# Attention loop skewed over whole head/batch pairs, two homes for each pair's buffers, x parts and mask rows kept in HBM

### Which function is being tuned?

```python
q = einsum('bsd,ed->bse', x, Wq).reshape(8, 128, 32, 128); k, v = ...  # 8 heads each
q = rope(rmsnorm(q, q_norm_w), pos); k = rope(rmsnorm(k, k_norm_w), pos)
k_all = concatenate([k_cache[block_table].reshape(8, 512, 8, 128), k], 1)   # v_all likewise
scores = einsum('bqhd,bkhd->bhqk', q, repeat(k_all, 4)) * SCALE
scores = where(valid, scores, -1e30)          # cached keys from cache_seqlens[b] on are masked
o = einsum('bhqk,bkhd->bqhd', softmax(scores), repeat(v_all, 4))
x = x + einsum('bse,de->bsd', o, Wo)
```

### What does the change do?

- KV, S, K and Q parts (KTP, QTP), X, mask and the small statistics get two halves, used by even and odd pairs.
- The step is skewed: step i scores pair i, projects pair i+1 (and the first half of q of pair i+2), transposes probabilities and multiplies with V for pair i-1, and projects the output of pair i-2. Four steps are unrolled at either end.
- The gather of pair i+1 in step i now waits for the transpose and split of pair i-1, not of pair i.
- Scores use one PSUM tensor instead of two in turn. Probabilities are transposed through two PSUM banks instead of five.
- Layer 1 splits its transposed output once and stores both parts in HBM; the loop loads them (512 KB a pair) instead of splitting x again on VectorE and GpSimd for each pair. One compact set of mask rows is stored in HBM, and each pair's is loaded and broadcast.
- The two additions of rope (`rope_sums`) and the small variance addition move from VectorE to GpSimd.
- Layer 3's adapters are gathered after the last pair instead of ahead of the loop.

```diff
-def gather(pool, v, j):
-
-    pool.tensor_copy(v["rows"][:, :], v["key_rows"][:, bass.ds(j * KCT, KCT)]).then_inc(v["rows_copied"], 1)
+def gather(pool, v, j, half):
+
+    pool.tensor_copy(v["rows"][:, half, :], v["key_rows"][:, bass.ds(j * KCT, KCT)]).then_inc(v["rows_copied"], 1)
     wait_apart(pool, v["rows_copied"], j + 1, v["passed"])
     for t in range(KCT):
-        pool.indirect_dma_start(v["KV"][:, t, :], None, v["kv_cache"],
-                                bass.IndirectOffsetOnAxis(ap=v["rows"][:, t:t + 1], axis=0))\
-            .then_inc(v["kv_loaded"], 16)
+        pool.indirect_dma_start(v["KV"][:, half, t, :], None, v["kv_cache"],
+                                bass.IndirectOffsetOnAxis(ap=v["rows"][:, half, t:t + 1], axis=0))\
+            .then_inc(v["kv_loaded"][half], 16)
 
 
...
+            def store_xT(k, u, b):
+                sp.wait_ge(yT_split, k + 1)
+                sp.dma_start(v["x_parts"][bass.ds(b, 1), :, :, :].rearrange("a p c d -> (a p) c d"), f32(yT_parts[u]))\
+                    .then_inc(v["x_stored"][u], 16)
+
+            def step(k, u, b):
+                load_piece(k, u, b)
+                if exists(k - 1):
+                    store_xT(k - 1, 1 - u, batch_before(u, b))
+
...
-                over_batches(sp, load_piece)
+                for u in range(2):
+                    sp.sem_inc(v["x_stored"][u], 16)
+                sp.wait_ge(mask_made, 1)
+                sp.dma_start(v["mask_rows"], v["mask"][0:B, 0, 0:L]).then_inc(v["mask_stored"], 16)
+                over_batches(sp, step)
+                store_xT(B - 1, 1, B - 1)
 
...
-                gather(pool, v, 0)
-                load_last_adapters(pool, v)
+                gather(pool, v, 0, 0)
+                gather(pool, v, 1, 1)
...
                 act.wait_ge(y_done, k + 1)
                 act.activation(row(b), y[u], ACT.Copy).then_inc(y_kept, 1)
                 act.wait_ge(yT_done, k + 1)
-                act.activation(xTr[:, bass.ds(b, 1), :, :].rearrange("p a c t -> p (a c t)"), SP[u][:, DM:2 * DM],
-                               ACT.Copy).then_inc(yT_kept, 1)
...
+                if exists(k - 2):
+                    act.wait_ge(v["x_stored"][u], 16 * (k // 2) + 16)
+                act.activation(yT_parts[u][:, 0, :], SP[u][:, DM:2 * DM], ACT.Copy).then_inc(yT_high, 1)
 
             def step(k, u, b):
                 high_low(k, u)
@@ -753,28 +786,29 @@
                     dve.wait_ge(x_copied, k + 1)
                 dve.tensor_tensor(y[u], SP[u][:, 0:DM], xo[u] if last_layer else xs[u], ALU.add).then_inc(y_done, 1)
 
+            def low_yT(k, u):
+                dve.wait_ge(yT_high, k + 1)
+                dve.tensor_tensor(yT_parts[u][:, 1, :], SP[u][:, DM:2 * DM], f32(yT_parts[u][:, 0, :]), ALU.subtract)\
+                    .then_inc(yT_split, 1)
...
+class Step:
+
+
+    def __init__(self, m, c):
+        self.m, self.c = m, c
+        self.fixed = isinstance(m, int)
+        self.n = 2 * m + c
...
+def over_steps(eng, body):
+
+
+    for n in range(-2, PEELED):
+        body(Step(0, n))
+    with eng.Fori(PEELED // 2, (N_IT - PEELED) // 2) as m:
+        for c in range(2):
+            body(Step(m, c))
+    for n in range(N_IT - PEELED, N_IT + 2):
+        body(Step(0, n))
+
...
-    pT_banks = [PP[0][:, :], PP[1][:, :], SP[1][:, 0:512], MB[:, :], SP[1][:, 512:1024]]
-
-    P_parts = [(PH[:, t % 3, :], PL[:, t % 3, :]) for t in range(KT - 1)] + [(OH[:, :], OL[:, :])]
-    q_bank = PP[1][:, :]
-    qT_bank, k_bank = SP[0][:, 0:512], SP[1][:, 512:1024]
-    kv_bank = SP[0][:, 512:512 + 2 * D]
+
+    score_bank = SP[0][:, :]
+    q_bank, turn_bank = SP[1][:, 0:512], SP[1][:, 512:1024]
+    pT_banks = [PP[0][:, :], PP[1][:, :]]
+    kv_bank = MB[:, 0:2 * D]
     halves = lambda t: t.rearrange("p (a n) -> p a n", a=2)
     AHEAD = NPIECE + 1
-
...
+            def load_x(j):
+                ge(sp, q_proj, j.n - 1)
+                ge(sp, kv_proj, j.n - 1)
+                sp.dma_start(X[:, j.half, :, :].bitcast(FP32),
+                             v["x_parts"][bass.ds(j.batch, 1), :, :, :].rearrange("a p c d -> (a p) c d"))\
+                    .then_inc(x_loaded[j.half], 16)
+
             def load_mask(j):
-                sp.dma_start(mask[:, 0:L], mask_all[:, bass.ds(j % B, 1), :].rearrange("p a n -> p (a n)"))\
-                    .then_inc(mask_loaded, 16)
-
-            def loads(i):
-                ge(sp, w_split, i + 1)
-                load_piece(i + AHEAD)
-                ge(sp, masked, REP * i + REP)
-                load_mask(i + 1)
-
+                ge(sp, masked, REP * (j.n - 1))
+                sp.dma_start(mask[:, j.half, 0:L], v["mask_rows"][bass.ds(j.batch, 1), :]
+                             .rearrange("a n -> (a n)").partition_broadcast(P)).then_inc(mask_loaded[j.half], 16)
+
+            def step(i):
+                if 0 <= i.c < N_IT - 1 or not i.fixed:
+                    ge(sp, w_split, i.n + 1)
+                    load_piece(i.n + AHEAD)
+                if i.at(3).exists and (i.c >= -1 or not i.fixed):
+                    load_x(i.at(3))
+                if i.at(2).exists and (i.c >= 0 or not i.fixed):
+                    load_mask(i.at(2))
+
+            sp.wait_ge(v["mask_stored"], 16)
+            for u in range(2):
+                sp.wait_ge(v["x_stored"][u], 16 * (B // 2 + 1))
+            load_x(Step(0, 0))
+            load_x(Step(0, 1))
             load_piece(NPIECE)
-            load_mask(0)
-            with sp.Fori(0, N_IT - 1) as i:
-                loads(i)
+            load_mask(Step(0, 0))
+            load_mask(Step(0, 1))
+            over_steps(sp, step)
...
+            def gather_kv(j):
+                wait_apart(pool, kT_done, j.n - 1, passed)
+                wait_apart(pool, v_split, j.n - 1, passed)
+                gather(pool, v, j.n, j.half)
+
+            def rope_sums(j, at, n, read, summed):
+
+                a, b, o = (t[:, at:at + n * D].rearrange("p (h d) -> p h d", h=n) for t in (rt1, rt2, roped))
+                H = D // 2
+                wait_apart(pool, read, j.n + 1, passed)
+                pool.tensor_tensor(o[:, :, 0:H], a[:, :, 0:H], b[:, :, H:D], ALU.subtract)
+                pool.tensor_tensor(o[:, :, H:D], a[:, :, H:D], b[:, :, 0:H], ALU.add).then_inc(summed, 1)
+
+            def q_rope_sums(j):
+                if j.at(-1).exists:
+                    wait_apart(pool, qT_done, j.n, passed)
+                rope_sums(j, 0, REP, q_mults, q_roped)
+
+            def k_rope_sums(j):
+                if j.at(-1).exists:
+                    wait_apart(pool, k_ready, j.n, passed)
+                rope_sums(j, QW, 1, k_mults, k_roped)
 
             def norms(j):
-                wait_apart(pool, q_var, j + 1, v["passed"])
-                wait_apart(pool, k_var, j + 1, v["passed"])
-                pool.tensor_tensor(rstd[:, :], var[:, :], neg_half[:, 0:REP + 1], ALU.pow).then_inc(rstd_done, 1)
+
+                wait_apart(pool, q_stats, j.n + 1, passed)
+                wait_apart(pool, kv_read, j.n + 1, passed)
+                pool.tensor_scalar(var[:, j.half, :], ssq[:, j.half, :], D * EPS, 1.0, ALU.add, ALU.mult)\
+                    .then_inc(var_done, 1)
+                wait_apart(pool, var_done, j.n + 1, passed)
+                pool.tensor_tensor(rstd[:, j.half, :], var[:, j.half, :], neg_half[:, 0:REP + 1], ALU.pow)\
+                    .then_inc(rstd_done, 1)
+
+            def normalise(j, h):
+                wait_apart(pool, rinv_done, REP * j.n + h + 1, passed)
+                pool.tensor_scalar(S[:, j.half, h, :], S[:, j.half, h, :], rinv[:, j.half, h:h + 1], 1.0, ALU.mult,
+                                   ALU.mult).then_inc(probs, 1)
+
+            def step(i):
+                now, ahead = i, i.at(1)
+                if ahead.exists and (i.c >= 1 or not i.fixed):
+                    gather_kv(ahead)
+                if ahead.exists:
+                    k_rope_sums(ahead)
+                    q_rope_sums(ahead)
+                if now.exists:
+                    normalise(now, 0)
+                    if 0 <= i.c < N_IT - 1 or not i.fixed:
+                        split_piece(i.n + AHEAD, i.n + 2)
+                if ahead.exists:
+                    norms(ahead)
+                if now.exists:
+                    for h in range(1, REP):
+                        normalise(now, h)
 
             split_piece(NPIECE, 1)
-            norms(0)
-            split_x(1)
-            step(0)
-            with pool.Fori(1, N_IT - 1) as i:
-                step(i)
-            step(N_IT - 1, last=True)
-            split_adapters(pool, v, 1, R3, v["adapters"][:, B * KC * R3:B * KC * R3 + DM], v["adapters3_in"],
-                           a_free=(scored, REP * N_IT), b_free=(pv_done, KT * (N_IT - 1) + 2))
+            over_steps(pool, step)
+            pool.wait_ge(kT_done, N_IT - 1)
+            pool.wait_ge(v_split, N_IT - 1)
+            load_last_adapters(pool, v)
```

(262 more changed lines are left out.)

505 lines of the change are left out of this document (201 added, 304 removed).

### What does the profiler show before the change?

One profiled execution on the slowest core, in us unless ns is written; L12 is line 12 of the kernel. 1 busy time (PEld: TensorE's weight loads), 2 busy tenths in 40 slices (PEclk: granted clock), 3 DMA queues, 4 the chain that ended last, 5 costly groups with the idle time before them and its releaser, 6 DMA issues. The chain is left out here.

```text
span 1373.4 us, 28999 instructions
## 1 busy us (share of the span) xinstructions
PE 1271.1 (93%) x7408; PEld 1106.9 (81%) x7408; DVE 1072.7 (78%) x2729; ACT 793.9 (58%) x2027; POOL 815.7 (59%) x837
## 2 busy tenths in 40 slices
PE   4889899999999999999899999999999999899989
PEld 3777688888888888888788888888888888788867
DVE  6743788888888888888688888888888888688833
ACT  3134566666666666666566666666666666566632
POOL 3452566666666666666566666666666666566631
PEclk8989999999999999999999999999999999999999
DMA  6021111111111111111111111111111111111101
GB/s 237 6 70 52 51 50 53 57 57 57 48 57 57 50 50 53 57 57 57 44 49 51 57 57 57 48 57 57 52 49 52 57 57 57 44 49 51 48 8 54
DMA packets 38206, 76.68 MB, mean 56 GB/s; under 512 B 7408, under 2 KB 17392, under 8 KB 38064
## 3 DMA queue, kind: packets, MB, share of 16 engines
q1 hardware_dynamic: 23664, 37.79, 8.9%
q0 software_dynamic: 12624, 34.10, 8.3%
q10 hardware_dynamic: 1904, 4.62, 0.9%
HBM read 65.99 MB, written 2.10 MB: 50 GB/s over the span
## 5 line engine op out<-in xcount | busy, mean ns | idle before, releaser
L579 POOL DMA_INDIRECT KV<-in_kv_cache,rows x256 | 253.4, 990 | 117.3 <-POOL rows L576 52.2
L970 ACT ACTIVATE S<-S,nbias,rstd 128x640 f32<-128x640 f32 x256 | 236.5, 924 | 126.2 <-DVE nbias L1096 119.3
L907 POOL TENSOR_SCALAR S<-S,rinv 128x640 f32<-128x640 f32 x256 | 230.4, 911 | 10.0 <-DVE rinv L1101 7.4
L1089 DVE CUSTOM_DVE_ANT_0 S<-SP,mask 128x640 f32<-128x640 f32 x256 | 210.2, 821 | 27.9 <-issue 13.7
L68 PE MATMUL SP<-KTH,QTH 128*128 128x320 f32 x512 | 158.6, 310 | 0.9 <-DVE mx L1089 0.8
L69 PE MATMUL SP<-KTL,QTH 128*128 128x320 f32 x512 | 158.7, 310 | 0.0
L70 PE MATMUL SP<-KTH,QTL 128*128 128x320 f32 x512 | 158.7, 310 | 0.0
L576 POOL COPY rows<-key_rows 128x4 uint32 (+1 forms) x64 | 11.8, 184 | 190.9 <-DVE VL L1118 165.0
L977 ACT ACTIVATE PH<-PP 128x512 fp32r<-128x512 f32 x128 | 77.0, 603 | 79.3 <-PE PP L1246 79.3
L917 POOL TENSOR_TENSOR rstd<-var,neg_half 128x5 f32<-128x5 f32 x64 | 77.4, 1210 | 75.5 <-DVE var L1061 75.5
L154 POOL TENSOR_TENSOR XL<-xTr,XH 128x512 fp32r<-128x512 f32 x64 | 82.8, 1294 | 60.7 <-DVE XH L1021 60.7
(11 more groups left out here) (226 smaller groups left out, 3722.4 us busy)
## 6 DMA issues: line engine op xcount, KB each, us to landing
Wraw<-in_W SPq DMA_DIRECT2D x69, 320.0 KB, 2.8
mask<-mask_all SPq DMA_DIRECT2D x64, 128.0 KB, 2.0
KV<-in_kv_cache,rows POOLq DMA_INDIRECT x256
resid<-in_x ACTq DMA_DIRECT2D x1, 2048.0 KB, 10.5
out<-S SPq DMA_DIRECT2D x8, 256.0 KB, 2.0
tabs<-in_W SPq DMA_DIRECT2D x3, 648.0 KB, 11.6
xTr<-in_xT ACTq DMA_DIRECT2D x1, 1792.0 KB, 11.8
rt<-in_W SPq DMA_DIRECT2D x4, 320.0 KB, 2.8
```

The source lines that it names most:

```text
L579: pool.indirect_dma_start(v["KV"][:, t, :], None, v["kv_cache"], bass.IndirectOffsetOnAxis(ap=v["rows"][:, t:t + 1], axis=0))\
L907: pool.tensor_scalar(S[:, h, :], S[:, h, :], rinv[:, h:h + 1], 1.0, ALU.mult, ALU.mult)\
L970: act.activation(S[:, h, :], S[:, h, :], ACT.Exp, bias=nbias[:, h:h + 1], scale=rstd[:, h:h + 1], accum_out=rsum[:, h:h + 1]).then_inc(exp ...
L1089: dve.tensor_tensor_reduce(out=halves(S[:, h, :]), in0=halves(SP[h % 2][:, :])[:, :, 0:NK // 2], in1=halves(mask[:, :]), scale=1.0, scalar ...
```

### How long did it take before?

| what | us |
|---|---|
| time, median of 3 (lowest to highest) | 1372.75 (1371.58 to 1373.46) |
| profiled execution: span | 1373.4 |
| TensorE matmul busy | 1271.1 (93%) |
| VectorE busy | 1072.7 (78%) |
| GpSimd busy | 815.7 (59%) |
| ScalarE busy | 793.9 (58%) |
| TensorE busy of 500 us from 200 to 700, at a granted clock of 0.99 | 475.52 |
| VectorE and GpSimd busy in the same stretch | 417.49 and 318.45 |
| TensorE busy of 85 us from 115 to 200 (layer 1's end, first pairs) | 74.20 |
| TensorE busy of 40 us from 1300 to 1340 (last pair, start of layer 3) | 33.54 |

### Faster or slower?

The edit saved 3.1% of the run time.

The changed kernel takes 1330.09 us (median of 4, 1329.98 to 1331.42) against 1372.16 us (1369.8 to 1373.46) of the kernel before on the same chips: a ratio of 0.9694, 95% interval 0.968 to 0.9708. The profiled execution's span is 1328.2 us, 45.2 less than 1373.4.

A forecast was written before the change was run, and what follows sets the result against it. TensorE was taken to bound the loop, busy about 475 of every 500 us. Removing its wait on the gather and adding the costs gave 1372.75 - 56 + 17 = 1334 us, range 1311 to 1362.

The forecast's parts named there:

- TensorE sets the end of the loop, and its one wait is on the gather: In the loop: TensorE busy about 475 of every 500 us; its one booked wait, on gathered keys, 53.6 us in 60 steps.
- The change gives the gather a whole step more of buffer: Gather in the loop: still starts with a V split early in a step, keys transposed near 11 us instead of about 9.
- The size of the gain, 0.89 us a step: TensorE's wait on gathered keys goes: 63 steps of 0.89 us are 56 us, a step falling from 18.34 to 17.45 us.
- The give-back, 17 us: Estimated costs of the change inside, before and behind the loop, 17 us in all, set against the gain of 56 us.
- Small waits of 0.1 us a step, 6 us: In the loop: single score tensor and two transpose banks make TensorE wait now and then for VectorE, 6 us.
- Ahead of the loop, 5 us: Before the loop: the last x parts go to HBM and back, costing 5 us.
- Behind the loop, 4 us: After the last pair: nine adapter gathers at about 1.25 us, most beside the last products, 4 us stick out.
- Fill and drain of the deeper skew, 2 us: Skewed order of the loop: adds 2 us of fill.
- The strongest way to the other side, GpSimd's chain at 18.9 us: GpSimd's 14 us of fixed-order work plus waits on VectorE become the cycle: about 1408 us, slower given one chance in ten.

### Why was the prediction right, and which of its steps were off?

**The main cause.** The changed kernel is faster because its loop no longer waits on a ring through the gather of keys and values. The median step fell from 18.21 to 17.30 us; from the first key transpose to the last it is 69.8 us less, and the parts ahead of and behind these marks take 24.6 us more, which leaves the 45.2 us by which the span is shorter. The step before was a closed ring: gathered keys transposed, then the rest of the pair's products up to the last one with V (8.54 us), split of the next V (1.86), gather and landing (7.94), each part waiting for the one ahead of it, 18.34 us in the step shown. TensorE's own work in that order needs 17.1 us: that was the step of a kernel in which it was busy for 498.62 of 500 us. That this ring set the step is shown by two runs of the kernel before that differ in one wait: with a second home for keys and values and the gather free of the V split it took 1297.35 us, with the wait put back 1371.95 us. In the changed kernel the ring is open because of the order in TensorE: the key transpose stands later in the step, and only part of the products with V lie behind it. With the transpose moved 4.1 us forward the changed kernel took 1601.74 us (one run), with a step of 22.16 us. What the other parts of the change (x parts from HBM, rope sums on GpSimd) did to the step was not tried one by one.

**"TensorE sets the end of the loop, and its one wait is on the gather."** Right as read: 53.6 us of waits became 0.6, and the step came down to TensorE's own work in the new order. That was read as one wait that can be taken out by itself. It was the visible end of two rings of nearly the same length. With the key transpose 1.4 us later in the old kernel the wait on the keys went and one of 0.67 us on the normalised probabilities came; the gain was 0.2%. That the change did not meet this second wait because its order uses the probabilities a step later is argued, not shown: with the second home alone the old order did not meet it either.

**"The change gives the gather a whole step more of buffer."** This step failed. The gather still starts behind the V split at the start of the same step (706.94 in the profile after), since the V split moved one step later with its pair. What opened the ring is the order in TensorE, half of which the prediction did give: the keys are wanted later (near 11 us into the step; measured 716.45 - 705.58 = 10.87). The other half is that the row copy comes earlier, 706.94 - 705.58 = 1.36 us behind the step's first score, where it came 716.50 - 714.44 = 2.06 behind it before:

```profile
705.05 0.39 PE L70 MATMUL MB<-WH,OL 128*128 x1
...
714.44 0.30 PE L68 MATMUL SP<-KTH,QTH 128*128 128x320 f32 x1
```

**The size of the gain, 0.89 us a step.** In size this was right for a median step (0.91 us), but by two errors against each other. The 53.6 us hold the two disturbed places, at which one wait lasts 4.03 and 3.97 us; the other 58 are 0.79 us each. And the idle time that the profile shows starts only when the last matmul has ended by the profile's model, while matmuls that start every 0.23 us are drawn 0.39 long there. The start of the last projection matmul (705.05) plus 0.23 is 705.28, and the key transpose began at 706.10: a hole of 0.82 us where 0.66 are shown. Over the loop the forecast was too small: 56 us less 6 for new waits is 50, and 69.8 were measured. Of these 57 are the median step, 63 times; 9 come from the two disturbed places, 11.2 us before and 2.4 after (where the descriptor was also less late, with 2.07 us ahead of it for 3.51; with the second home alone and 3.58 and 3.61 us ahead of it, it cost 3.4 us); the rest lies in the first steps. About 8 us are no gain, as that much work moved outside the marks (below). The Trainium skill says of matmul busy time, in Trainium Kernel Development and Optimization, section Performance Expectations, that it is a bad metric for closeness to the peak because matmuls are pipelined; this trace agrees, with 95% busy in a loop whose median step could fall by 6% (18.21 to 17.10 us).

**The give-back, 17 us.** This term was mis-sized. No row stood behind its parts, and outside the loop 24.6 us were given back where 11 were forecast. The loop gained 20 us more than forecast and the ends lost 14 us more. Some 8 us of either are the work that moved past the marks; that the other 12 and 6 went against each other, and the sum met the time to 4 us, is luck. Small waits of 0.1 us a step, 6 us: 11.8 us in all were measured, but 9.8 of them in the first and last steps and only 2.0 between 220 and 1165 us. Ahead of the loop, 5 us: attention's first matmul came 8.3 us later than before (139.10 against 130.76), 5.6 of them because TensorE waited 8.01 us for the x parts on their way through HBM where it had waited 2.45. The timeline of the changed kernel shows it, with its last store issued from 131.00 on and the load at 135.82:

```profile
130.43 0.66 PE L826 MATMUL SP<-ident,S 128*128 128x128 f32 x4 [0.78 <-DVE S L787]
139.10 0.80 PE L70 MATMUL SP<-WH,X 128*128 128x512 f32 x1 [8.01 <-DMA X<-x_parts]
```

By the page of the profile the 512 KB store and load take 3.3 and 4.0 us from issue to landing (medians), one behind the other.

Behind the loop, 4 us: TensorE idled 6.37 us ahead of layer 3 where it had idled 1.72, so 4.65. Nine adapter gathers and their splits end at 1273.82, some 2 us after the last product's sum:

```profile
1266.64 0.95 POOL L562 DMA_INDIRECT KV<-in_b,adapter_rows  x1 [0.30 <-issue]
...
1272.56 1.26 POOL L151 TENSOR_TENSOR PL<-KV,PH 128x512 fp32r<-128x512 f32 x1
```

Fill and drain of the deeper skew, 2 us, is the term left over. Outside the first and last key transposes the changed kernel is 69.8 - 45.2 = 24.6 us longer, 8.3 and 4.65 of them as above. About 8 us are work that only moved past these marks, an estimate from the matmul rows (q of the first pair 2.8 ahead, 5.3 behind), and some 4 us are left for fill and drain and for layer 3. A part of it is the clock: in the 12 us from 133 to 145 it was granted at 0.58, near its lower level of 1.2 GHz (0.5), against 0.78 before, after the long idle stretch.

**The strongest way to the other side, GpSimd's chain at 18.9 us.** Not met. GpSimd's order of work fits into 17.17 us with idle time left (its row copy waited 0.99 us for the V split). Its normalisations even became shorter, 805 ns on average for 911.

**What the change left.** With two homes alone, in the old order, the old kernel took 1297.35 us, 33 us less than the changed one. By the spans (1297.4 and 1328.2) its attention starts 8.8 us earlier (130.32 against 139.10), lasts 1116.9 us against 1138.5, and layer 3 takes 0.5 us less. So the skew, the x parts in HBM and the late adapter gathers together cost more here than they brought. Of the 21.6 us inside attention 13 are the step, 17.30 against 17.10 us at the median, though TensorE is busy throughout in both. A likely reason, an estimate and not tried: the first product behind a transpose takes 0.09 us more than the next ones (716.80 to 717.12 against 0.23), and the skewed order has seven such places in a step where the old one has four. How the other 9 us divide was not tried either. That kernel used one batch's mask row for all pairs to make room, so a full one would have to find 5 KB a partition elsewhere.

### What carries over to other kernels?

When the busiest engine waits a little in every step for a gather or load, follow the way round from that wait back to itself (consumer, last use that frees the home, refill, landing). If every part of it waits for the one ahead, it is a ring. It is then worth the step less the engine's own work, and it passed a late descriptor on to the next step too. Look for a second ring of nearly the same length before moving one instruction, and try the second home for the one buffer in the ring before a new order for the whole loop. Where a ring is only just open (here by 0.8 to 1.7 us, an estimate), a small move in the order can close it again.

### What did the runs show of the hardware?

- One key transpose of 0.6 us placed 4.1 us earlier in the step cost 272 us (1330.09 to 1601.74, one run). The median step grew from 17.30 to 22.05 us, where 19.7 was expected: behind a wait of 3.33 us the granted clock was 0.50, the level of 1.2 GHz, for 3.1 us, and the gathered keys landed 0.8 us later.
- In the kernel before, waits of 0.66 and 0.83 us went with a granted clock of 0.99. Behind the one of 4.03 us it was 0.65 over the next 7.5 us (667.5 to 675).
- Twice in a run one descriptor of a gather on GpSimd is issued late: 3.51 and 3.67 us of idle time ahead of it before, where the others have 0.30, and 2.07 and 2.06 us after. No run shows why.
- The same 128x640 multiplication on GpSimd took 805 ns on average after and 911 before, where it ran beside VectorE's rope additions; one of these took 1.01 us and the equal one just ahead of it 0.72 us. The trace shows the overlap; no run isolated it.
- A gather takes GpSimd 1.25 us a descriptor (0.95 and 0.30 of issue), and the keys could be used 3.0 us after the last one began (721.42 to 724.44). In the changed kernel with its key transpose moved forward it was 3.84 us.
